# Seven PSUM banks in the round with one shared for the products with V, norm transposes one slot later, experts' products two slots earlier

## The diff under test

The round of banks has seven members instead of six. O0 and O1 use bank 7 alone: the two groups of a pair (n even, n odd) lie in its two halves, signal once for both, and ScalarE copies both with one instruction into OT. T of stages 0 and 2 goes one step later, and in TensorE's order stands ahead of the O0 of its step. E0 to E7 and CT go two steps earlier. In the others' order the copy of OT stands behind the other pieces of its step.

```diff
--- before.py
+++ after.py
@@ -64,7 +64,8 @@
                    ("br", 2 * EXPERTS))
 
 UNITS = 3 * GROUPS
-RING = 6
+RING = 7
+O_BANK = 7
 
 
 
@@ -111,17 +112,17 @@
 LONG = ("V", "PR", "FF", "E")
 
 FLOW = {
-    0: (("LNa", 0, 0, -21), ("LNb", 0, 0, -19), ("XB", 0, 0, -17), ("T", 0, 0, -18), ("Q", 0, 0, -16),
+    0: (("LNa", 0, 0, -21), ("LNb", 0, 0, -19), ("XB", 0, 0, -17), ("T", 0, 0, -17), ("Q", 0, 0, -16),
         ("SPLIT", 0, 0, -15), ("K", 0, 0, -15), ("SPLIT", 0, 1, -14), ("V", 0, 0, -14), ("LOAD", 0, 0, -12),
         ("LOAD", 0, 1, -11), ("AT", 0, 0, 22), ("PR", 0, 0, 23), ("LNa", 1, 0, 24), ("LNb", 1, 0, 25),
         ("T", 1, 0, 27), ("FF", 1, 0, 29)),
-    2: (("LNa", 2, 0, -21), ("LNb", 2, 0, -19), ("T", 2, 0, -18), ("Q", 2, 0, -16),
+    2: (("LNa", 2, 0, -21), ("LNb", 2, 0, -19), ("T", 2, 0, -17), ("Q", 2, 0, -16),
         ("SPLIT", 2, 0, -15), ("K", 2, 0, -15), ("SPLIT", 2, 1, -14), ("V", 2, 0, -14), ("LOAD", 2, 0, -12),
         ("LOAD", 2, 1, -11), ("AT", 2, 0, 22), ("PR", 2, 0, 23),
         ("LNa", 3, 0, 24), ("LNb", 3, 0, 25), ("T", 3, 0, 26), ("R", 3, 0, 27), ("RT", 3, 0, 27),
         ("RT", 3, 1, 28), ("RT", 3, 2, 29), ("RT", 3, 3, 30), ("GT", 3, 0, 31),
-        ("GB", 3, 0, 32), ("E", 3, 0, 35), ("E", 3, 1, 36), ("E", 3, 2, 37), ("E", 3, 3, 38), ("E", 3, 4, 39),
-        ("E", 3, 5, 40), ("E", 3, 6, 41), ("E", 3, 7, 42), ("CT", 3, 0, 44)),
+        ("GB", 3, 0, 32), ("E", 3, 0, 33), ("E", 3, 1, 34), ("E", 3, 2, 35), ("E", 3, 3, 36), ("E", 3, 4, 37),
+        ("E", 3, 5, 38), ("E", 3, 6, 39), ("E", 3, 7, 40), ("CT", 3, 0, 42)),
 }
 
 
@@ -145,12 +146,13 @@
             if engines == "tensor":
                 group = 0.5 if kind in ("O0", "O1") else 0
             else:
-                group = 0 if kind in ("S", "MS", "M") else 2
+                group = {"S": 0, "MS": 0, "M": 0, "O1": 2.2}.get(kind, 2)
             out.append(((BODY * at + step, group, 0, -at, k), (kind, s, b, n)))
         for k, (kind, stage, n, step) in enumerate(FLOW[s] + ((("PAD", 0, 0, -18),) if at == 0 else ())):
             if step < 0:
                 step -= NORM_AHEAD.get(at, {}).get(kind, AHEAD.get(at, 0))
-            place = (step, 1) if engines == "tensor" else (step + 1, 1) if kind in LONG else (step, 2)
+            ahead_of_o = kind == "T" and stage in (0, 2)
+            place = (step, 0.3 if ahead_of_o else 1) if engines == "tensor" else (step + 1, 1) if kind in LONG else (step, 2)
             out.append(((BODY * at + place[0], place[1], 1, -at, k), (kind, stage, b, n)))
     return [piece for _, piece in sorted(out)]
 
@@ -170,8 +172,8 @@
     out = []
     if kind in JOBS:
         out += [(f"bank_full{bank}", 1), (f"bank_drained{bank}", 1)]
-    if kind == "O1":
-        out += [(f"bank_full{6 + n % 2}", 1), (f"bank_drained{6 + n % 2}", 1)]
+    if kind == "O1" and n % 2:
+        out += [(f"bank_full{O_BANK}", 1), (f"bank_drained{O_BANK}", 1)]
     if kind in SETTLED:
         out.append(("dve_step", settled(piece)))
     out += {"LNa": [("var_ready", 1), ("rstd_ready", 1)], "LNb": [("xn_ready", 1)], "XB": [("x_biased", 1)],
@@ -995,7 +997,11 @@
 
                 if piece is None:
                     return None
-                return 6 + piece[3] % 2 if piece[0] == "O1" else COUNTS.bank.get(piece)
+                return O_BANK if piece[0] == "O1" else COUNTS.bank.get(piece)
+
+            def pair(stage, batch, n):
+
+                return "O1", stage, batch, n | 1
 
             def full(eng, piece):
 
@@ -1211,26 +1217,27 @@
                                        QS[r, at, 4 * g + j, kt * P:], start=False, stop=(k == len(heads) - 1),
                                        skip_group_check=True)
                 if kind == "O0":
-                    o = ps[:, 6 + n % 2, :]
+                    o = ps[:, O_BANK, n % 2 * PIX:(n % 2 + 1) * PIX]
                     drained(pe, ("X", stage, batch, 3 * n))
                     drained(pe, ("X", stage, batch, 3 * n + 1))
                     if n == 0:
                         drained(pe, ("V", stage, batch, 0))
-                    drained(pe, ("O1", stage, batch, n), 1)
+                    drained(pe, pair(stage, batch, n), 1)
                     for j in range(4):
                         pe.matmul(o[32 * j:32 * j + 32, 0:PIX], V[:, at, 0, 4 * n + j, :],
                                   PT[:, pt_slot(piece, 3 * n + j // 2), (j % 2) * PIX:(j % 2 + 1) * PIX],
                                   start=True, stop=False, skip_group_check=True)
                 if kind == "O1":
-                    o = ps[:, 6 + n % 2, :]
+                    o = ps[:, O_BANK, n % 2 * PIX:(n % 2 + 1) * PIX]
                     drained(pe, ("X", stage, batch, 3 * n + 2))
                     for j in range(4):
                         mm = pe.matmul(o[32 * j:32 * j + 32, P:PIX], V[:, at, 1, 4 * n + j, :],
                                        PT[:, pt_slot(piece, 3 * n + 2), j * P:(j + 1) * P],
                                        start=False, stop=True, skip_group_check=True)
-                    mm.then_inc(sems[f"bank_full{6 + n % 2}"], 1)
+                    if n % 2:
+                        mm.then_inc(sems[f"bank_full{O_BANK}"], 1)
                 if kind == "OX":
-                    drained(pe, ("O1", stage, batch, n))
+                    drained(pe, pair(stage, batch, n))
                     for t in range(2):
                         mm = pe.transpose(d[:, t * P:(t + 1) * P], OT[:, n % 2, t * P:(t + 1) * P], F("ident"))
                 if kind == "AT":
@@ -1322,11 +1329,11 @@
                     full(act, piece)
                     pt_free(act, piece)
                     act.activation(PT[:, pt_slot(piece, n), :], bank(piece), ACT.Exp).then_inc(drain(piece), 1)
-                if kind == "O1":
+                if kind == "O1" and n % 2:
                     full(act, piece)
+                    full(act, earlier_unit("OX", stage, batch, n, 3, GROUPS))
                     full(act, earlier_unit("OX", stage, batch, n, 2, GROUPS))
-                    act.activation(OT[:, n % 2, :], ps[:, 6 + n % 2, 0:PIX], ACT.Copy)\
-                        .then_inc(sems[f"bank_drained{6 + n % 2}"], 1)
+                    act.activation(flat(OT), ps[:, O_BANK, :], ACT.Copy).then_inc(sems[f"bank_drained{O_BANK}"], 1)
                 if kind == "AT":
                     full(act, piece)
                     full(act, ("PR", stage, batch - 1, 0))
@@ -1349,7 +1356,7 @@
 
                 earlier = earlier_unit("X", *piece[1:], PT_RING, UNITS)
                 if earlier:
-                    full(eng, ("O1", *earlier[1:3], earlier[3] // 3))
+                    full(eng, pair(*earlier[1:3], earlier[3] // 3))
 
 
             def vector_piece(dve, piece):
```

## The program it belongs to

```python
    t = _to_tokens(x)
    t = t + _L2_attn_ref(_ln_t(t), L2_attn_w_in, L2_attn_b_in, L2_attn_w_out, L2_attn_b_out)
    t = t + _L2_ffn_ref(_ln_t(t), L2_ffn_weight)
    t = t + _L3_attn_ref(_ln_t(t), L3_attn_w_q, L3_attn_w_k, L3_attn_w_v, L3_attn_w_o)
    t = t + _L3_ffn_ref(_ln_t(t), L3_ffn_We, L3_ffn_be, L3_ffn_Wr, L3_ffn_br, L3_ffn_Wo, L3_ffn_bo)
    x = _from_tokens(t, x)
...
    def _L3_attn_ref(x, w_q, w_k, w_v, w_o):
        ...
        scores = jnp.einsum('bhqd,bhkd->bhqk', q, k) / jnp.sqrt(jnp.asarray(d_k, x.dtype))
        causal = jnp.tril(jnp.ones((t, t), dtype=bool))
        scores = jnp.where(causal, scores, jnp.asarray(-jnp.inf, scores.dtype))
        attn = jax.nn.softmax(scores, axis=-1)
        y = jnp.einsum('bhqk,bhkd->bhqd', attn, v)
        y = y.transpose(0, 2, 1, 3).reshape(b, t, h * d_k)
        return y @ w_o.T

    def _L3_ffn_ref(X, We, be, Wr, br, Wo, bo):
        router_logits = jnp.einsum('bsd,ed->bse', X, Wr) + br
        router_weights = jax.nn.softmax(router_logits, axis=-1)
        top_k_weights, top_k_indices = jax.lax.top_k(router_weights, TOP_K)
        expert_outputs = jnp.einsum('bsd,ehd->bseh', X, We) + be
        gathered = jnp.take_along_axis(expert_outputs, top_k_indices[..., None], axis=2)
        combined = jnp.sum(top_k_weights[..., None] * gathered, axis=2)
        return jnp.einsum('bsd,hd->bsh', combined, Wo) + bo
```

## Where the time went without the edit

| | before |
|---|---|
| three runs, median | 663.61 us (662.3, 663.61, 663.61) |
| profiled execution, its own time | 662.7 us |
| its span | 660.9 us |
| PE busy | 599.0 us (91%) |
| DVE busy | 446.4 us (68%) |
| ACT busy | 327.8 us (50%) |
| POOL busy | 117.7 us (18%) |
| mean granted TensorE clock | 0.966 |

### Its profile

How to read it: one execution, slowest core, us unless ns; L and a number is a source line. 1 busy time by engine, 2 the same in 40 slices (tenths; PEclk the granted TensorE clock), 3 DMA queues, 4 the chain that set the end, 5 groups by cost and what they waited for, 6 DMA issues and landing times.

```text
span 660.9 us, 11320 instructions
## 1 busy us (share of the span) xinstructions
PE 599.0 (91%) x4224; PEld 408.0 (62%) x4224; DVE 446.4 (68%) x1273; ACT 327.8 (50%) x552; POOL 117.7 (18%) x115
## 2 busy tenths in 40 slices
PE   9884875868999999999999979999999999999897
PEld 4743433646777777777767757576575756565443
DVE  4768857757577577577577584876768576776464
ACT  2436677617656666566566553353443535353110
POOL 2121000260323313303203302011030200000000
PEclk9886899888999999999999989999999999999999
DMA  9500000475225224234134132214050220000000
GB/s 337 217 0 0 1 0 11 95 209 155 74 76 148 70 81 148 59 91 144 50 96 144 41 105 77 69 40 120 0 150 11 74 87 17 1 17 1 16 15 17
DMA packets 40254, 50.66 MB, mean 77 GB/s; under 512 B 4052, under 2 KB 33492, under 8 KB 39892
## 3 DMA queue, kind: packets, MB, share of 16 engines
q1 hardware_dynamic: 40200, 49.94, 24.7%
HBM read 35.11 MB, written 14.68 MB: 75 GB/s over the span
## 4 chain that ended last, share of the span: by engine, by line
PE 61%; DVE 15%; issue 2%; ACT 2%; DMA 1%; SPq 1%; POOL 0%; DVEq 0%; ACTq 0%
PE ps L1264 14%; PE ps L1147 8%; PE ps L1139 7%; PE ps L1221 5%; PE ps L1210 5%; DVE nmax L1431 4%; PE ps L1131 4%; PE ps L1206 3%; PE ps L1190 3%; PE ps L1228 2%; DVE acc L1511 2%; PE ps L1185 2%; PE ps L1182 2%; PE ps L1180 2%; DVE xn L1387 2%
## 5 line engine op out<-in xcount | busy, mean ns | idle before, releaser
L1431 DVE TENSOR_REDUCE nmax<-ps 128x2 f32<-128x512 f32 (+1 forms) x192 | 130.8, 687 | 78.7 <-PE ps L1190 50.6
L1324 ACT ACTIVATE PT<-ps 128x512 f32<-128x512 f32 x192 | 113.2, 597 | 116.2 <-PE ps L1210 114.6
L1264 PE MATMUL ps<-wm,xnT 128*128 128x512 f32 x256 | 119.9, 599 | 0.7
L1091 POOL TENSOR_TENSOR rstd<-ve,fix 128x2 f32<-128x2 f32 x32 | 22.2, 693 | 321.5 <-DVE ve L1382 321.5
L1318 ACT ACTIVATE QS<-ps 8x1024 bf16<-8x1024 f32 x64 | 65.0, 1016 | 27.2 <-PE ps L1195 25.2
L1210 PE MATMUL ps<-QS,KS 110*128 110x256 bf16 (+3 forms) x512 | 74.7, 247 | 0.0
L1511 DVE SCALAR_TENSOR_TENSOR acc<-ps,gate,acc 128x256 f32<-128x256 f32 x128 | 61.6, 481 | 18.5 <-PE ps L1264 16.2
L1264 PEld LDWEIGHTS ps<-wm,xnT 128*128 128x128 f32 x256 | 45.1, 190 | 39.7 <-issue 38.1
L1139 PE MATMUL ps<-xnT,by_dim 128*128 128x256 f32 x256 | 62.6, 391 | 2.2 <-ACT xnT L1289 2.2
L1111 POOL TENSOR_TENSOR parts<-rest,fix 128x512 bf16<-128x512 f32 x30 | 38.1, 1268 | 138.4 <-DVE rest L1400 100.2
L1206 PE MATMUL ps<-fixb 128*128 128x256 bf16 (+1 forms) x192 | 60.1, 313 | 2.3 <-DVE nmax L1431 2.0
(11 more groups left out here) (215 smaller groups left out, 948.5 us busy)
## 6 DMA issues: line engine op xcount, KB each, us to landing
parts_dram<-parts SPq DMA_DIRECT2D x32, 384.0 KB, 3.1
QS<-parts_dram SPq DMA_DIRECT2D x96, 128.0 KB
KS<-parts_dram SPq DMA_DIRECT2D x96, 128.0 KB, 2.6
wt<-wt_dram SPq DMA_DIRECT2D x1, 2562.0 KB, 19.6
wm<-wm_dram SPq DMA_DIRECT2D x1, 2449.0 KB, 13.2
xc<-x_dram SPq DMA_DIRECT2D x8, 256.0 KB, 5.5
out_dram<-res SPq DMA_DIRECT2D x8, 256.0 KB, 2.1
w<-w_dram SPq DMA_DIRECT2D x1, 845.0 KB, 7.8
```

The source lines that it names most:

```text
L1264: mm = pe.matmul(d, normT(stage, batch)[:, c, t * P:(t + 1) * P], M("We", c * EXPERTS * CH + e * 2 * CH, 2 * CH), start=(c == 0), stop=(c ...
L1324: act.activation(PT[:, pt_slot(piece, n), :], bank(piece), ACT.Exp).then_inc(drain(piece), 1)
L1431: dve.tensor_reduce(group[:, 0, :] if part == 0 else group[:, 1, 2 * part - 2:2 * part], bank(piece).rearrange("p (j n) -> p j n", n=w_), ...
```

## On the chip

The edit hardly moved the run time (-0.33%).

The changed kernel takes 658.87 us (median of 20 runs) where the kernel before takes 661.54 us (20 runs): a ratio of 0.9967, 95% interval 0.9955 to 0.9979. Its profiled execution took 659.65 us, with a span of 657.9 us and a mean granted clock of 0.965.

What follows compares the result with a forecast made beforehand. The prediction took TensorE to bound the attention stages. Its terms, 2 + 1.5 + 1.5 + 0 + 0.5, gave 5.5 us, cut to 4.5 us because closed holes often reopen: 663.6 to 659.1 us, range 655.5 to 663.8 us.

Steps and rivals of the forecast that it cites:

- TensorE is the bound: Attention stages: TensorE busy 58.47 of 60 us between 240 and 300 us, so only holes in its row can be won.
- Transposes one step later: Norm transposes wait for xn 2.9 us between 190 and 380 us; one slot later removes Q, K, V's waits, 2 us.
- At the meeting of the attentions: Transposes wait 2.8 us and a score product 1.1 us for nmax; a seventh bank should win 1.5 of 3.9 us.
- The granted clock: Just behind these holes the clock is 0.66, costing about 3.4 us over 10 us; half a chance counted, 1.5 us.
- The tail: Earlier experts' products fill the 1.30 us hole before attn's last transpose but cover the router less; nothing, within 1.5 us.
- The start: Start of the attention: the change may give 0.5 us.
- The other side: OT's transposes wait for one longer copy, some 0.2 us in each of 16 bodies; meeting holes stay; ends near 666 us.

## Review

### Why the prediction was right in sum and wrong in its terms

The forecast was 659.1 us, 4.5 us less than the 663.6 us known then; the time is 658.87 us, but the kernel before has since come out at 661.54 us, so the change is worth 2.7 us. The direction and the range hold, the terms do not: a gain that was put at a quarter of its size and two losses that were not seen cancel. That the forecast came so near is luck.

The main cause of the outcome: in the first attention the later transposes of the normed rows (T), together with the seventh bank, take 0.98 us off every body, that is, off the work on one image (25.15 to 24.16 us, 7.87 us in eight bodies). Two losses eat most of it. In the three full bodies of the second attention the experts' earlier products cost 5.47 us (121.11 us with them, 115.64 us with them put back; 1.56 us of this are the clock of one execution). The transposes and banks win back 1.25 us there, so that 4.22 us are lost against before; and the start of the attention loses 3.21 us. With the experts alone put back the kernel took 654.98 us where the kernel before took 661.0 us, a ratio of 0.9897 instead of 0.9967.

**"TensorE is the bound."** This held where TensorE is kept fed: with the experts put back it is busy 38.38 of 38.55 us in a full body of the second attention. With the experts early it waits for VectorE there.

**Transposes one step later are worth 2 us.** This is the term that failed most, in two ways. Its size was read from the wait rows, 0.42 us for each T that waits for xn. TensorE's timeline of the kernel before has more around it:

```profile
239.05 0.38 PE L1210 MATMUL ps<-QS,KS 110*128 110x256 bf16 x2
239.85 0.63 PE L1131 MATMUL ps<-fix,xn 128*128 128x128 f32 x4 [0.42 <-DVE xn L1387]
...
240.42 0.39 PE L1190 MATMUL ps<-KS,QS 110*128 110x256 bf16 x2
240.64 0.28 PE L1195 MATMUL ps<-fixb,nparts 128*128 128x128 bf16 x2
240.96 0.28 PE L1206 MATMUL ps<-fixb 128*128 128x256 bf16 x1
```

From the start of the pair at L1210 to the start of T are 0.80 us; where nothing waits such a pair takes 0.22 us to the next start (L1190 to L1195). The hole is 0.58 us, not 0.42, since the drawn end of a matmul reaches beyond the start of the next. Another 0.21 us hole without any row for it follows behind L1195 (0.32 us to the next start, elsewhere 0.11); with seven banks alone this one is gone and the hole ahead of T is 0.70 us (0.92 less 0.22). That is what the later T wins once seven banks are there: 0.72 us a body (24.88 to 24.16 us). The Trainium skill, "Perfetto Trace Analysis", section "Tensor Engine Instruction (MATMUL, LD_WEIGHTS)", says that a matmul's end is computed from its size and not observed; the rows here agree, with 0.38 us drawn for a pair that gives way after 0.22 us.

The second way: the term was taken as the transposes' own. With the transposes alone moved, the kernel took 1.0013 of before and a body 25.31 us, 0.16 us more. With the banks alone it took 0.9963 and a body 24.88 us. Only both give 24.16 us. With six banks T's new place falls on the bank that the feed-forward's product (FF) filled six products earlier, and VectorE's addition empties it late, so T waits 0.75 us. With seven banks T takes the bank of an X, which ScalarE empties. Setting seven back to six in the changed kernel with the experts put back brought 25.30 us a body and those 0.75 us waits back, and left the shared bank and the single copy of OT without any gain in time. In all these runs the later step of T, its place ahead of O0 and the later place of OT's copy moved together; what each of the three is worth stays open. The Trainium skill, "PSUM — Partial Sum Buffer", section "Specifications (TRN2)", gives eight banks per partition, all of which this kernel uses; so the products with V had to give one up for the round to have seven.

**At the meeting of the attentions a seventh bank covers the wait behind nmax, 1.5 us in all.** It did not. With the banks alone changed, the three holes of this stretch stay at 0.87, 1.11 and 1.95 us (1.92 before). The 1.11 us hole ahead of an X was read as a wait for a bank, but it has the same length with six banks and with seven. It comes from ScalarE's order: ScalarE waits 2.31 us for the router's logits from VectorE, and only then copies the maxima into QS, for which the X waits (here in the changed kernel):

```profile
383.53 0.21 ACT L1343 ACTIVATE lg<-lg 128x16 f32<-128x16 f32 x1 [2.31 <-DVE lg L1488]
383.76 1.02 ACT L1325 ACTIVATE QS<-ps 8x1024 bf16<-8x1024 f32 x1
```

What shrank is the 1.92 us hole, to 0.87 us, and the later T did it: at a granted clock of 1.00 the stretch took 27.56 us with the transposes alone moved and 28.16 us with the banks alone changed, 0.60 us apart. The whole stretch is only 0.34 us shorter in the changed kernel because it holds one expert product of 1.7 us more; without that product it would be some 2.1 us shorter, of which the later T makes 0.6 us and the clock, by the next point, most of the rest.

**The granted clock, half a chance of 1.5 us.** The stretch had a mean clock of 0.89 before and 0.94 after. With the banks alone changed it has the holes of before and kept 1.00, and took 28.16 us instead of 30.77: 2.6 us is what the clock cost the kernel before in its profiled execution, near the 3.4 us at which the whole fall had been put. Between the changed kernel and the one in which only the transpose of the result (CT) is put back, whose orders agree up to there, the stretch took 30.43 us at 0.94 and 29.15 us at 1.00: 1.28 us from the clock. So the size was about right, but the condition was not shown: the same holes stand beside a clock of 0.89 in one execution and 1.00 in another, and no run shows that the change is what kept it.

**The tail, nothing, within 1.5 us.** The rest behind the last full body is 1.44 us shorter (136.69 to 135.25), but one expert product of 1.7 us has moved out of it, so it lost some 0.3 us: the term held. As forecast, the 1.30 us hole ahead of the last transpose of attn is gone, and the router's hole grew, from 0.47 to 0.90 us, with a new one of 1.29 us ahead of CT. But the question was put to the tail alone, and the step that failed is that the experts' move was not followed into the full bodies. Each lost 0.8 us against before, one of them 2.6 us: 39.78, 41.56 and 39.77 us where the kernel before has 38.96 to 38.97. The earlier place leaves the step in which VectorE works off the router without a product that keeps TensorE busy. It shows as a wait of CT for acc (1.69 to 1.90 us), but CT is not the cause: with CT alone put back the bodies stayed at 39.8 to 40.1 us, and TensorE waited for nparts, acc and xn instead. With the products put back too they took 38.55 us.

**The start, half a microsecond won.** It lost 3.21 us. The step that failed was to read the new place of T only on TensorE, and not in ScalarE's order. There T was ahead of a 3.61 us copy of the rows that pick the maxima, and is now behind it, so that TensorE waits 4.54 us for the first xnT where it was 0.75. The transposes alone moved cost the start 3.17 us. With that copy moved behind T the kernel took 0.9942 of before and the start 59.88 us; 1.26 us stay, and the banks alone cost 1.05 us (59.67 us).

**The other side: one longer copy of OT costs 0.2 us a body.** It was not seen. The banks with the single copy, alone, take 0.27 us off a body. The time given for this side, 666 us, is a little short of its own terms: 16 bodies at 0.2 us on 663.6 us are 666.8 us.

### What to carry to other kernels

- In a round of buffers, moving one product changes which earlier product's buffer it gets. Look up the piece that held it last and which engine empties it, before and after; here the same move was worth -0.72 us a body with seven banks and +0.16 us with six.
- An engine that works in a fixed order is kept busy by long, independent pieces that stand beside the busy time of another engine. Before moving such pieces, look at what the other engine does at the place they leave; and follow a moved piece in the order of every engine that handles it, in the first body as well as in the steady ones.
- Price a hole from start to start of the instructions around it, against the same pair elsewhere, and measure a kernel of even bodies from mark to mark.

### What the runs showed of the hardware

The same hole did not always cost the same. Ahead of CT in the second full body the changed kernel has a wait of 1.90 us, and the granted clock right behind it is 0.66 (that is, mostly at the lower of its two levels, 1.2 and 2.4 GHz):

```profile
467.20:472.00 4.80, 4.78 (x49) 3.04 (x49) 3.10 (x12) 2.94 (x5) 0.00 (x0) 0.66 0.16 55
472.00:477.00 5.00, 4.95 (x38) 4.28 (x36) 2.35 (x6) 2.28 (x5) 0.55 (x1) 0.99 0.01 3
```

The kernel that differs only in ScalarE's 3.61 us copy at the start (PAD, one step later) has the same order and the same 1.90 us wait there, and kept its clock:

```profile
437.93:477.93 40.00, 38.10 (x264) 25.41 (x263) 27.35 (x84) 16.43 (x27) 6.25 (x6) 1.00 0.23 67
```

That body took 40.00 us, against 41.56 us. So 1.56 us of the 4.22 us lost in these three bodies of the changed kernel are the clock of one profiled execution and not of the schedule. The two kernels with the early experts that kept their clock, that one and the one with CT alone put back, took 119.56 and 119.62 us for the three bodies, 2.7 us over the kernel before and 3.9 us over the kernel with the experts put back (115.64 us). What decides whether the clock falls behind such a hole stays open.
